# A hybrid block (banded attention, two expert layers, full attention) on one core: full attention with the second router inside it, and three reorderings in the banded loop

### What does this kernel compute?

```python
x = x + banded_attention(layernorm(x), Wq, Wk, Wv, Wo)          # scores * 1/8, band of 128 keys back
x = x + ffn(layernorm(x), w_router, w1, b1, w2, b2)
x = x + full_attention(layernorm(x), W)
x = x + ffn(layernorm(x), w_router, w1, b1, w2, b2)

def full_attention(x, W):
    q, k, v = split(x @ W, 3)
    scores = triu(q @ k.T / sqrt(128))
    scores = where(scores == 0, -9e15, scores)
    return softmax(scores) @ v

def ffn(x, ...):
    probs = softmax(x @ w_router)                 # 8 experts
    topk_w, topk_idx = top_k(probs, 2)
    out = gelu(x @ w1[e] + b1[e]) @ w2[e] + b2[e]  # of the two experts of each token
    return sum(out * weights)
```

### What was edited?

The hardware loop over the batches of the full attention is written out, the projections read the transposed activations directly instead of from a copy, and the second router becomes part of that stage: the class that served the first router now serves both. Its ten steps for group j are placed at fixed chunk numbers (ROUTE_AT[j] and up to 6 later), groups 0 to 2 in batch 0, 3 to 5 and the beginning of 6 in batch 1, the rest of 6 and all of 7 behind the last chunk. The router's transposes, logits and counts use the transpose bank that the current chunk does not use. GpSimd scatters from three buffers. The separate router stage and the block that numbered its rows are gone. In the banded loop the count comes one step later, the output projection of the unit before stands ahead of the transpose of the sums, and the router's chained VectorE instructions carry fewer separate semaphore increments.

```diff
@@ window_stage
-        ROOT, TURN, LOGITS, EXPS, COUNT = (2, 2), (3, 2), (4, 0), (4, 1), (6, 0)
+        ROOT, TURN, LOGITS, EXPS, COUNT = (2, 2), (3, 2), (4, 0), (4, 1), (6, 1)
...
                         if b == 3:
+                            project_out(u - 1, (c - 1) % CHUNKS, sb)
                             turn_sums(u)
-                            project_out(u - 1, (c - 1) % CHUNKS, sb)
                         values(c, b, u, G)
@@ class Router
-    def link(self, ins):
+    def link(self, ins, alone=False):
         self.ch.link(ins)
-        stand_alone(self.ch.eng, self.s)
+        if alone and not isinstance(self.ch.base, int):
+            stand_alone(self.ch.eng, self.s)
@@ full_stage
+        def at(b, g, step):
+            now = NCH * b + g
+            return [j for j in range(NSB) if ROUTE_AT[j] + step == now]
+
+        ROUTE_AT = [first[4 * j % BTILES + 4] + 1 + NCH * (j // 4) for j in range(NSB)]
+        ROUTE_AT[3], ROUTE_AT[7] = NCH + 5, 2 * NCH + 2
+        END, MORE = 2 * NCH, 9
+        STATS, ROOT, NORMALISE, TURN, LOGITS, EXPS, CHOOSE, SUM, COUNT, SLOTS = 0, 0, 1, 2, 3, 3, 4, 5, 6, 6
...
+        def bank(g):
+            return pt[:, (g - 1) % 2, :, :].rearrange("p a b -> p (a b)")
...
         @block.tensor
-            with pe.Fori(0, BATCH) as b:
-                pe.wait_ge(S["xs"], START + b + 1)
+            def route(b, g, now):
+                for j in at(b, g, TURN):
+                    rt.turn(pe, j, bank(now))
+                for j in at(b, g, LOGITS):
+                    rt.logits(pe, j, bank(now)[:, 0:few])
+                for j in at(b, g, COUNT):
+                    rt.count(pe, j, bank(now)[:, 0:few])
+
+            def routed(b, g):
+                for j in at(b, g - 1, TURN):
+                    pe.wait_ge(rt.S["xs"], START + j + 1)
+                for j in at(b, g - 1, LOGITS):
+                    pe.wait_ge(rt.S["sh"], START + j + 1)
+                for j in at(b, g - 1, COUNT):
+                    pe.wait_ge(rt.S["slot"], START + j + 1)
+
+            for b in range(BATCH):
+                xs = s.xT[:, b * SEQ:(b + 1) * SEQ]
...
                 def turn(g):
                     i, c, k0, n = chunk[g]
                     pe.wait_ge(S["p"], START + NCH * b + g + 1)
                     pe.wait_ge(S["pt"], START + NCH * b + max(g - 1, 0))
+                    routed(b, g)
...
                 for g in range(NCH):
                     turn(g)
+                    if at(b, g, TURN) or at(b, g, LOGITS) or at(b, g, COUNT):
+                        pe.wait_ge(S["pt"], START + NCH * b + g)
+                        route(b, g, g)
...
+            for now in range(NCH, NCH + MORE):
+                ...
+                route(1, g, now)
+            rt.sums(pe, ps[:, 0, 0:EXPERTS])
         @block.scalar
+            def route(b, g):
+                for j in at(b, g, ROOT):
+                    rt.root(act, j)
+                for j in at(b, g, EXPS):
+                    rt.exponentials(act, j)
+                for j in at(b, g, TURN):
+                    rt.read(act, j, bank(g))
...
                     read(g)
+                    route(b, g)
+            for g in range(NCH, NCH + MORE):
+                route(1, g)
         @block.vector
+            def route(b, g):
+                for j in at(b, g, SLOTS):
+                    rt.assign(dve, j, bank(g)[:, 0:few])
+                    rt.slots(dve, j)
+                for j in at(b, g, LOGITS):
+                    rt.shift(dve, j, bank(g)[:, 0:few])
+                for j in at(b, g, CHOOSE):
+                    rt.order(dve, j)
+                    rt.choose(dve, j)
+                for j in at(b, g, SUM):
+                    rt.accumulate(dve, j)
+                for j in at(b, g, STATS):
+                    ch.wait()
+                    rt.statistics(dve, j)
+                for j in at(b, g, NORMALISE):
+                    rt.normalise(dve, j)
...
-                nc.vector.tensor_copy(xs[:, :], s.xT[:, bass.ts(b, SEQ)]).then_inc(S["xs"], 1)
...
+                    route(b, g)
                 for i in range(chunk[NCH - 2][0], BTILES):
                     finish(i)
                 assert ch.n == MARKS
+            for g in range(NCH, NCH + MORE):
+                route(1, g)
+            rt.table(dve, ps[:, 0, 0:EXPERTS], past, skip, emf)
         @block.gpsimd
+            pool.wait_ge(s.s_zeroed2, 16 * ZERO_DMAS)
+            for j in range(NSB):
+                rt.second(pool, j)
+                rt.scatter(pool, j, range(SB_TILES))
+            rt.scattered(pool)
@@ bass_hybrid
-        with nc.Block() as block:
-
-            @block.gpsimd
-            def _(pool):
-                for k in range(TOPK):
-                    nc.gpsimd.iota(s.xw[:, k, :, HID].bitcast(I32), pattern=[[P, TILES]], base=k * TILES * P,
-                                   channel_multiplier=1)
         tail_stage(nc, m, s, rt)
...
         full_stage(nc, m, s)
-        norm_stage(nc, m, 3, s, router=True)
         expert_stage(nc, m, 3, s)
```

More of the change, by code:

```diff
@@ L100 @@
     "norm1": ROUTE + " high", "experts1": EXPERT,
-    "norm2": NORM + " xT", "full": "xs proj qk v s copy u bias p w0 t pt pv pre pre_sb o chain tri",
+    "norm2": NORM + " xT", "full": "proj qk v s copy u bias p w0 t pt pv pre pre_sb o chain tri",
     "norm3": ROUTE, "experts3": EXPERT,
@@ L140, in combine, with norm_stage @@
         ch.link(nc.vector.tensor_tensor(s.x[:, r, :], s.x[:, r, :], got[:, k, r, :], ALU.add))
-def norm_stage(nc, sems, tag, s, first=False, router=False, collect=False):
-    split = router and not s.split
+def norm_stage(nc, sems, tag, s, first=False, collect=False):
     with ExitStack() as ctx:
@@ L159, in norm_stage @@
         S = s.signals[f"norm{tag}"]
[L160 to L177, removed]
+        xn = m.sb(f"xn{tag}", [P, 2, SB_TILES, P])
         if collect:
@@ L186, in normalised @@
         def normalised(i):
-            return s.xw[:, 0, tiles(i), 0:HID] if router else xn[:, i % 2, :, :]
-        if split or collect:
+            return xn[:, i % 2, :, :]
+        if collect:
             @block.sync
             def _(sp):
[L192 to L196, removed]
+                fetch_outputs(sp, s, got)
         @block.vector
@@ L228, in normalise @@
                 ch.link(nc.vector.reciprocal(rstd[:, r], tmp[:, 0, r]))
-                if not router and i >= 2:
+                if i >= 2:
                     dve.wait_ge(S["tp"], START + i - 1)
@@ L313, in _ @@
-            if router:
-                ch.link(nc.vector.memset(acc[:, 0, :], 0.0))
-            for i in range(NSB + 2):
-                if router and 0 <= i - 2 < NSB:
-                    shift(i - 2)
+            for i in range(NSB + 1):
                 if i < NSB:
                     statistics(i)
-                if 0 <= i - 1 < NSB:
+                if i > 0:
                     normalise(i - 1)
-                if router and 0 <= i - 2 < NSB:
-                    choose(i - 2)
-                    assign(i - 2)
@@ L325, in _ @@
-            if router:
-                groups()
-            if split:
-                for e in range(EXPERTS):
-                    dve.wait_ge(S["high"], START + e + 1)
-                    nc.vector.tensor_tensor(s.w1[:, e, :].bitcast(F32R), s.w1[:, e, :], s.w1h[:, e, :].bitcast(F32),
-                                            ALU.subtract)
         @block.scalar
@@ L339, in _ @@
                     nc.scalar.copy(high[:, :, :], w[:, :, :]).then_inc(S["high"], 1)
-            for i in range(NSB + 2):
-                if router and 0 <= i - 2 < NSB:
-                    r = tiles(i - 2)
-                    act.wait_ge(S["sh"], START + i - 1)
-                    nc.scalar.activation(ex[:, r, :], sh[:, r, :], ACT.Exp).then_inc(S["ex"], 1)
+            for i in range(NSB + 1):
                 if i < NSB:
@@ L347, in _ @@
                     nc.scalar.activation(tmp[:, 0, tiles(i)], tmp[:, 5, tiles(i)], ACT.Sqrt).then_inc(S["std"], 1)
-                if 0 <= i - 1 < NSB:
+                if i > 0:
                     act.wait_ge(S["tp"], START + i)
-                    if router:
-                        if i >= 3:
-                            act.wait_ge(S["lg"], START + i - 2)
-                        nc.scalar.copy(xs[:, (i - 1) % 2, :], tp[:, (i - 1) % 2, :]).then_inc(S["xs"], 1)
-                        nc.scalar.copy(s.xw[:, 1, tiles(i - 1), 0:HID],
-                                       s.xw[:, 0, tiles(i - 1), 0:HID]).then_inc(S["xc"], 1)
-                    else:
-                        nc.scalar.copy(s.xT[:, (i - 1) * SB:i * SB], tp[:, (i - 1) % 2, :]).then_inc(S["xT"], 1)
-            if split:
-                act.wait_ge(s.s_late, 64)
-                for e in range(EXPERTS):
-                    nc.scalar.copy(s.w1h[:, e, :], s.w1[:, e, :]).then_inc(S["high"], 1)
+                    nc.scalar.copy(s.xT[:, (i - 1) * SB:i * SB], tp[:, (i - 1) % 2, :]).then_inc(S["xT"], 1)
         @block.tensor
```

(159 more changed lines are left out.)

107 lines of the change are left out of this document (28 added, 79 removed).

### What did one profiled run look like?

The page is one execution under the profiler, slowest core; times in us unless marked ns, Lnnn a source line. Parts: engine busy times, 40 slices in busy tenths (PEclk is TensorE's granted clock), DMA queues, the critical chain, the costliest instruction groups (busy, mean ns, idle before and its releaser), DMA issues. The chain is left out here.

```text
span 1652.3 us, 35398 instructions
## 1 busy us (share of the span) xinstructions
PE 1296.9 (78%) x9684; PEld 1011.8 (61%) x9684; DVE 1046.4 (63%) x3737; ACT 915.1 (55%) x2319; POOL 782.1 (47%) x808
## 2 busy tenths in 40 slices
PE   0699999999999899999981878916989944188891
PEld 0466666666666666666650878913775843187891
DVE  5666766767667677676764455555886877244563
ACT  1377767767667676767751444513866844044450
POOL 4356657666576756757662344510000007633451
PEclk9799999999999999999995888957999975588896
DMA  5799992000000000000003212140000001122115
GB/s 185 130 208 207 205 207 44 1 9 5 1 14 0 14 1 7 8 1 14 1 10 121 60 56 60 54 103 0 2 1 0 0 5 53 47 63 57 58 57 153
DMA packets 129385, 91.77 MB, mean 56 GB/s; under 512 B 9115, under 2 KB 122030, under 8 KB 128992
## 3 DMA queue, kind: packets, MB, share of 16 engines
q1 hardware_dynamic: 118848, 71.32, 20.3%
q0 software_dynamic: 9248, 16.94, 3.1%
q10 hardware_dynamic: 1152, 2.13, 0.4%
HBM read 30.86 MB, written 61.64 MB: 56 GB/s over the span
## 5 line engine op out<-in xcount | busy, mean ns | idle before, releaser
L969 DVE CUSTOM_DVE_ANT_0 sc<-ps,mask 128x256 f32<-128x256 f32 x518 | 198.5, 420 | 182.5 <-PE ps L784 172.5
L1119 POOL TENSOR_TENSOR rot<-rot,sin 128x512 f32<-128x512 f32 x132 | 179.6, 1360 | 234.8 <-DVE rot L978 234.8
L891 ACT ACTIVATE sc<-sc,mx 128x256 f32<-128x256 f32 x516 | 256.8, 501 | 22.1 <-DVE mx L969 13.2
L1264 POOL DMA_INDIRECT yt<-yo,xt x160 | 160.1, 1001 | 200.5 <-DVE yo L1364 172.5
L899 ACT COPY pT<-pt 128x512 f32<-128x512 f32 x257 | 150.3, 585 | 161.0 <-PE pt L794 151.6
L784 PE MATMUL ps<-K,Q 64*128 64x256 f32 x1036 | 189.7, 433 | 3.7 <-DVE mx L969 2.8
L422 POOL DMA_INDIRECT xg<-xw,slot x64 | 62.1, 970 | 243.1 <-DVE slot L284 225.4
L1324 ACT ACTIVATE hT<-ph,b 128x256 f32<-128x256 f32 x320 | 125.5, 475 | 88.9 <-PE ph L1287 88.9
L794 PE MATMUL pt<-ident,sc 128*128 128x128 f32 x1028 | 171.9, 291 | 0.0
L807 PE MATMUL po<-pT,V 128*64 128x128 f32 x2048 | 171.5, 289 | 0.0
L1305 PE MATMUL py<-w2s,hT 128*128 128x128 f32 x1280 | 161.3, 281 | 1.3 <-ACT hT L1324 1.2
(11 more groups left out here) (261 smaller groups left out, 2922.9 us busy)
## 6 DMA issues: line engine op xcount, KB each, us to landing
xg<-zeros SPq DMA_DIRECT2D x76, 520.0 KB, 9.9
xt<-xg SPq DMA_DIRECT2D x80, 130.0 KB, 2.1
got<-yt SPq DMA_DIRECT2D x32, 256.0 KB, 5.3
yt<-yo,xt POOLq DMA_INDIRECT x160, 2.3
x<-in_hidden SPq DMA_DIRECT2D x8, 256.0 KB, 8.3
w<-in_w SPq DMA_DIRECT2D x1, 2048.0 KB, 8.8
out_x<-x SPq DMA_DIRECT2D x8, 256.0 KB, 4.3
cos<-in_cos SPq DMA_DIRECT2D x1, 1024.0 KB, 7.3
```

The costliest lines, as they stand in the source:

```text
L891: nc.scalar.activation(sc[:, b, h, :], sc[:, b, h, :], ACT.Exp, scale=-1.0, bias=mx[:, b, h:h + 1], accum_out=ls[:, c % 2, b, h:h + 1]).th ...
L969: nc.vector.tensor_tensor_reduce(sc[:, b, h, :], ps[:, h, 0:2 * P], (mask0 if b == 0 else mask)[:, :], -float(HD) ** -0.5, 3e38, ALU.add, ...
L1119: nc.gpsimd.tensor_tensor(rot[:, which, :], rot[:, which, :], s.sin[:, pos(sb)], ALU.mult).then_inc(S["pool"], 1)
L1264: nc.gpsimd.indirect_dma_start(out=s.yt, out_offset=bass.IndirectOffsetOnAxis(ap=xt[:, k, r, HID:HID + 1].bitcast(U32), axis=0), in_=yo[:, ...
```

### What were the times without the change?

| | |
|---|---|
| time, median of 3 | 1650.35 us |
| the profiled execution's own time, and its span | 1654.07 us, 1652.3 us |
| TensorE matmul busy | 1296.9 us (78%) |
| VectorE, ScalarE, GpSimd busy | 1046.4, 915.1, 782.1 us |
| mean granted TensorE clock | 0.897 of full speed |
| full attention | about 1134 to 1339 us of the span |
| second router | about 1339 to 1444 us of the span |

### What happened to the run time?

Run time went down by 3.1%.

The changed kernel takes 1602.03 us (median of 4 runs, 1600.75 to 1603.44) against 1653.38 us of the kernel before on the same chip (4 runs, 1648.68 to 1658.37): a ratio of 0.9689, 95% interval 0.9654 to 0.9724. The profiled execution has a span of 1601.0 us, against 1652.3.

The account below looks back on a forecast made before the run. TensorE was taken to bound the banded loop, GpSimd's 64 serial scatters the second router behind attention. Sum: 1650 - 30 - 71 + 35 - 6 - 2 = 1576 us, range 1548 to 1606.

Parts of the forecast that it names:

- The scatters off the path: Behind full attention: 64 serial scatters of the second router take 105 us; with only the last group left, 71 us go.
- The banded loop: Banded part: moving output projection and count wins most of TensorE's 32 and 11 us waits, taken as 30 us.
- the projection bank: Banded loop: the bank that the later transpose holds longer gives back some of the gain; no separate size.
- Writing the batches out and dropping the copy: Full attention: unrolling the batches and dropping the copy of the activations give back about 6 us.
- The initialising block: The initialising block that goes was forecast to save 2 us.
- The step that failed: Full attention: each of six or so router groups taken in costs 5 to 6 us, 35 us in all.
- three waits a group: Router inside attention: three places where TensorE must wait for another engine before reusing a transpose bank, within 5 to 6 us.
- two activation table loads: Router inside attention: each group adds two table loads of 1.28 us, counted within its 5 to 6 us.
- The rival: Attention: engines' work adds end to end, 91 us against 71; banded wait only shifts; about 1665 us; slower had chance 0.03.

### Why was the prediction right, and where a term of it missed?

The prediction was 1576 us, range 1548 to 1606; the kernel took 1602.03 us, 0.9689 of the kernel before. Direction and range held, but the gain of 51 us is two thirds of the 74 forecast, and one term misses by more than the rest together.

**Main cause of the measured gain.** More than half of it is the banded loop's: in the traces that part ends 28.9 us earlier (874.6 to 845.7 us), since TensorE no longer waits for GpSimd's broadcast and for the running sums (29.7 and 10.8 us before, under 1 us after). With the output projection alone put back behind the transpose of the sums, the kernel lost some 18 of these us. Moving the second router into attention gave the larger single saving and also the larger single cost. The stretch behind attention fell by 70.6 us, and attention grew by 57.0, so that 13.6 us are left; 9.3 of these belong to the written-out batches and the dropped copy. The first router's last group, the first experts and the last stretch are shorter by 3.2, 3.6 and 2.1 us.

**The scatters off the path.** Before the change GpSimd issued 64 indirect DMAs behind attention, 1.27 us apart, while TensorE was busy 32 of 105 us. The stretch from attention's last row block to the first load of the second experts fell from 108.6 to 38.0 us. The forecast said 71 us less, from the first scatter's start and the last one's end with one group of eight scatters left. In fact two groups scatter there, 21 us from the first to the last, but the first of them begins 8 us behind the last row block and not a whole chain of 19 us later; the two errors cancel, and that part of the hit is luck. The loads of the experts follow the last scatter by the same 9 us as before. With the router's work moved behind attention again, all else as changed, that stretch is 122.6 us and the kernel's ratio in a single run 0.980 instead of 0.969: by the traces the place inside attention saves 84.6 us and costs 66.3.

**The banded loop.** Forecast: 30 us, most of the 32 us that TensorE waited for GpSimd's broadcast and the 11 us that the count waited for the running sums. Measured: this part ends 28.9 us earlier. Both waits vanished, 29.7 and 10.8 us over the whole part, and 17.9 us of waits for VectorE's maxima came in their place (20.7 against 2.8 us). The forecast had the projection bank give some back instead, and TensorE's waits on that bank grew by some 3 us only. TensorE was also busy 10.3 us less for the same 5972 matmul records, a term that the forecast did not have. So the two waits were rightly named, but that their sum came out near 30 us is in part luck. With the output projection put back behind the transpose of the sums, the wait for the broadcast was back with 24.8 us and the kernel lost some 18 us (ratio 0.9799 against 0.9689). That the rest belongs to the later count was not shown by a run of its own. The end of this part varied from 845.7 to 856.5 us between traces that share its code, so 28.9 us is good to some 10 us.

**Writing the batches out and dropping the copy.** Forecast: 6 us. Measured with the router behind the attention: 204.9 to 195.6 us, 9.3 us; TensorE's wait for the copy, 7.7 us before, is gone.

**The initialising block.** Forecast: 2 us. It stood in the stretch of the first router's last group, which is 3.2 us shorter.

**The step that failed: what the router costs inside attention.** The forecast charged 5 to 6 us a group, 35 us in all. It measured 66.3 us (195.6 us without, 261.9 with the router inside), 9.5 us for each of the seven groups begun there or 11 for each of the six finished. The charge was less than VectorE's 7.6 us a group alone, so it can hold only if most of that work falls into time in which VectorE is idle; the forecast named three waits a group and put no price of their own on them. The runs showed three things in its place:

- VectorE's work costs time though it has idle time. With the router behind and 206 instructions that nobody waits for (43 us) at its places, attention grew by 32.9 us. They delay the running sum of row blocks, on which TensorE's next matmul into the same bank waits (20.2 us in 14 waits, 2.8 without). In the changed kernel TensorE waits 0.1 us at that matmul and elsewhere instead, so the 32.9 us show what such a load costs and not by which wait it costs here. Without the router VectorE is idle for about 44 of attention's 195.6 us; that the load did not fit because it comes in bursts is argued, as no run spread it evenly.
- TensorE's own router matmuls are 17.7 us, about 2.5 us a group, as forecast.
- The placing of the steps: most stood no more than one chunk behind the step that feeds them. Spread over 11 chunks instead of 7, attention fell from 261.9 to 247.5 us: TensorE was idle 7.7 us less, and busy 6.7 us less for the same matmuls at a clock of 0.93 instead of 0.92.

32.9 + 17.7 + 14.4 is 65 of the 66.3 us. That is a tally of three differences from different kernels; the first and the last both hold a share of the clock, and nothing shows that they add up. How the 66.3 us divide between VectorE's load and the exchanges stays open.

Part of this is the clock. In attention TensorE's mean granted clock went from 0.98 to 0.92, and of the 66.3 us some 14 are attention's own matmuls at that clock: TensorE is busy 31.9 us more with the router inside (216.25 against 184.33), and 17.7 of them are the router's. With the router's square root and all its later steps one chunk later TensorE was idle 8 us less and busy 6.1 us more, at 0.89, and attention fell by only 1.8 us. The Trainium skill, "TensorE: Matmul & The Clock Gate", Part 1, has the array at 1.2 GHz when idle or cold and at 2.4 GHz when busy; the granted clocks here agree (0.50 and 1.00 in the stretches of the last section).

**A term that the forecast named and that is nothing.** The 35 us counted two activation table loads of 1.28 us a group on ScalarE, and the wait list of the changed kernel put the largest of TensorE's new waits (18.4 us in 7) down to ScalarE, just where the roots are. With ScalarE's square root left out and no table changed, attention took 262.0 us against 261.9 with both, and the kernel's ratio stayed at 0.969. ScalarE waited 19.5 us for the variance instead of 10.5 and 10.2 us for the router's transposes instead of 2.3: of the 18 us that the 14 loads take, 17 came back as these two waits, 9 of them for VectorE. The Trainium skill, "ScalarE: Activation LUTs", section "What ACT_TABLE_LOAD costs", gives about 1283 ns for the load and about 2.66 us for a whole switch of sets with a drain; an estimate from that page would have charged 5.3 us a group. The load measures 1283 ns here too, but no drain shows beside it: at 1161.34 us a load starts 0.02 us behind the copy before it, and the exponential follows 1.29 us after the load's start. The price of the loads for the kernel was nil.

**The rival.** The way named for a slower end was 14 us a group, 91 us in all, and no gain in the banded loop. It put the time at about 1665 us, where its own terms add up to 1662 (1650 - 71 + 91 - 6 - 2). The groups cost 9.5 to 11 us, a price between the forecast's and the rival's; the banded loop kept its gain of 28.9 us. Without that gain the kernel would still have been some 22 us faster than before, so either half of the rival failed by itself. The time lies 4 us inside the upper end of the range.

### What carries over to other kernels?

When work goes into another stage, don't price it by the idle share of its engines. Ask for each burst which result of the host stage it delays, and for each exchange how far the producer is ahead of the consumer in both in-order queues. Here 43 us of work on an engine with 44 us to spare cost 33 us. Against the same router left behind attention, taking its serial scatters off the path saved 85 us and cost 66, so count both sides; the placing of the steps (7 against 11 chunks) was worth another 14 us of attention, though a single run of the whole kernel did not show it. And a wait list names the last releaser: before believing in it, take its work away and see if the wait moves.

### What did the runs show of the hardware that was not expected?

A stop of 3.54 us inside a dense stretch cost more than the stop. TensorE in the changed kernel, 1159 to 1168 us (start, us, line, operation, tiles, count, idle before):

```profile
1159.00 1.05 PE L1356 MATMUL bpo<-bV,bpT 128*128 128x129 f32 x8
1163.59 0.66 PE L1347 MATMUL bpt<-ident,U 128*128 128x128 f32 x4 [3.54 <-ACT U L1425]
1164.09 0.63 PE L339 MATMUL bpt<-ident,r_xw 128*128 128x128 f32 x4
1164.56 1.74 PE L1338 MATMUL bps<-kT,qT 128*128 128x512 f32 x2
1166.09 1.93 PE L1356 MATMUL bpo<-bV,bpT 128*128 128x129 f32 x8
```

Eight matmuls of the same form take 1.05 us before the stop and 1.93 us behind it. The granted clock in stretches of the same trace:

```profile
1156.00:1163.00 7.00, 4.06 (x29) 3.34 (x27) 5.70 (x24) 4.78 (x9) 0.00 (x0) 1.00 0.00 0
...
1163.60:1164.20 0.60, 0.60 (x5) 0.55 (x6) 0.25 (x1) 0.60 (x2) 0.20 (x1) 1.00 0.00 0
...
1164.80:1165.40 0.60, 0.60 (x2) 0.17 (x1) 0.57 (x2) 0.60 (x2) 0.00 (x0) 0.50 0.10 27
...
1166.00:1168.00 2.00, 2.00 (x10) 1.91 (x9) 1.28 (x3) 1.18 (x3) 0.00 (x0) 0.50 0.00 0
1168.50:1172.00 3.50, 3.50 (x28) 3.02 (x27) 2.64 (x13) 2.16 (x6) 0.00 (x0) 1.00 0.00 0
```

The clock is full (2.4 GHz) up to the stop and through it, and still in the first 0.6 us of work behind it. It is at half (1.2 GHz) from 1164.8 to 1168.0 us, while TensorE is working without a break, and full again by 1168.5 us.
